# Two layers with attention on one core: TensorE's program order in the odd steps is turned round, and the value products of two steps are issued together

**Profile.** One profiled execution on the slowest core, in us unless ns is written; L12 is line 12 of the kernel. 1 busy time (PEld: TensorE's weight loads), 2 busy tenths in 40 slices (PEclk: granted clock), 3 DMA queues, 4 the chain that ended last, 5 costly groups with the idle time before them and its releaser, 6 DMA issues. The chain is left out here.

```text
span 2573.9 us, 43160 instructions
## 1 busy us (share of the span) xinstructions
PE 2449.1 (95%) x13984; PEld 1557.5 (61%) x13984; DVE 1767.6 (69%) x4221; ACT 1221.6 (47%) x3463; POOL 839.5 (33%) x1251
## 2 busy tenths in 40 slices
PE   5899999999999999998999999999999998999997
PEld 3556666656666666554556555555555555788885
DVE  5777778787787777878487877868787877312222
ACT  2354544454444445455366656665655656211111
POOL 2343433444443344333143444433333434000000
PEclk9999999999999999997999999999999998999998
DMA  9233221212232222122222122322212142701000
GB/s 348 87 116 100 99 83 63 103 60 98 83 107 83 70 79 83 63 84 102 99 95 100 55 76 91 116 67 79 99 41 88 67 161 91 274 33 70 37 17 37
DMA packets 101613, 238.34 MB, mean 93 GB/s; under 512 B 19688, under 2 KB 23784, under 8 KB 96784
## 3 DMA queue, kind: packets, MB, share of 16 engines
q1 hardware_dynamic: 101392, 235.60, 25.7%
HBM read 155.28 MB, written 80.30 MB: 92 GB/s over the span
## 5 line engine op out<-in xcount | busy, mean ns | idle before, releaser
L348 POOL TENSOR_SCALAR lay_w<-lay_w,lay_rs 128x128 f32<-128x128 f32 (+3 forms) x1024 | 684.7, 678 | 1287.5 <-DVE lay_rs L301 1286.7
L335 ACT ACTIVATE lay_w<-bank,lay_nmax 128x128 f32<-128x128 f32 (+3 forms) x1024 | 540.5, 528 | 840.1 <-DVE lay_nmax L288 833.5
L288 DVE TENSOR_REDUCE lay_nmax<-bank 128x1 f32<-128x128 f32 (+3 forms) x1024 | 492.6, 482 | 376.9 <-PE bank L238 374.6
L250 PE MATMUL bank<-all_ident,lay_w 128*128 128x128 f32 x2560 | 471.3, 285 | 12.2 <-ACT lay_pt L318 8.7
L250 PEld LDWEIGHTS bank<-all_ident,lay_w 128*128 128x128 f32 x2560 | 294.9, 142 | 240.0 <-issue 159.6
L649 DVE SCALAR_TENSOR_TENSOR lay_lut_w<-lay_eq,lay_lut,lay_lut_w 128x528 f32<-128x528 bf16 x480 | 413.5, 861 | 1.7
L318 ACT ACTIVATE lay_pt<-bank 128x128 f32<-128x128 f32 (+3 forms) x768 | 319.6, 416 | 67.4 <-PE bank L250 66.8
L1657 PE MATMUL bank<-lay_f_h,lay_f_w 128*128 128x512 f32 (+1 forms) x1056 | 256.2, 395 | 0.0
L234 PE MATMUL bank<-lay_kt,lay_qt 64*128 64x128 f32 (+3 forms) x1024 | 237.6, 489 | 15.3 <-ACT lay_w L335 13.8
L1657 PE MATMUL bank<-lay_m_h,lay_m_wqkv 128*128 128x512 f32 x768 | 236.2, 422 | 0.0
L234 PE MATMUL bank<-lay_m_kt,lay_m_qt 32*128 32x256 f32 (+3 forms) x1024 | 228.0, 483 | 3.3 <-ACT lay_w L335 3.0
(11 more groups left out here) (157 smaller groups left out, 3052.8 us busy)
## 6 DMA issues: line engine op xcount, KB each, us to landing
h_work<-lay_hh SPq DMA_DIRECT2D x60, 512.0 KB, 3.0
lay_h<-h_work SPq DMA_DIRECT2D x15, 2048.0 KB, 8.0
x_work<-lay_x SPq DMA_DIRECT2D x24, 1024.0 KB, 4.7
lay_x<-x_work SPq DMA_DIRECT2D x24, 1024.0 KB, 5.9
w_work<-lay_lut_w SPq DMA_DIRECT2D x32, 528.0 KB, 3.1
lay_f_w<-w_work SPq DMA_DIRECT2D x11, 1536.0 KB, 12.0
lay_m_h<-h_work SPq DMA_DIRECT2D x8, 2048.0 KB, 8.0
lay_lut_w<-in_idx_dram SPq DMA_DIRECT2D x32, 264.0 KB, 2.8
```

The costliest lines, as they stand in the source:

```text
L250: mm = pe.transpose(self.bank[self.TURNED[u % len(self.TURNED)]][:, to * P:(to + 1) * P], self.w[:, u % self.WR, m * P:(m + 1) * P], self. ...
L288: dve.tensor_reduce(self.nmax[:, u % self.SMALL:u % self.SMALL + 1], self.scores(u)[:, 0:n * P], AX, ALU.max, negate=True).then_inc(self.s ...
L335: act.activation(self.w[:, u % self.WR, 0:n * P], self.scores(u)[:, 0:n * P], ACT.Exp, bias=self.nmax[:, k:k + 1], accum_out=self.sums[:, ...
L348: pool.tensor_scalar(w, w, self.rs[:, k:k + 1], 1.0, ALU.mult, ALU.mult).then_inc(self.s_norm, 1)
```

**Old kernel.**

| | before |
|---|---|
| median of 3 runs | 2577.93 us (2572.36 to 2586.91) |
| profiled execution, its own time | 2575.81 us |
| its span | 2573.9 us |
| PE busy | 2449.1 us (95%), 13984 matmuls |
| DVE busy | 1767.6 us (69%) |
| ACT busy | 1221.6 us (47%) |
| POOL busy | 839.5 us (33%) |
| granted TensorE clock, mean | 0.981 |
| chain that ended last | nearly all on PE: L1657 10%, L666 5%, L234 1%, L250 1% |

**Reference program.**

```python
def layer(x, c, wmod, attn, ffn):
    sa, ca, ga, sb, cb, gb = modulation(silu(c) @ wmod)
    h = layernorm(x) * (1 + ca) + sa
    x = x + gate(ga) * attn(h)
    h = layernorm(x) * (1 + cb) + sb
    return x + gate(gb) * ffn(h)

# layer 0, attn: 32 query heads of 64, 8 key heads, RoPE, causal (lower)
# layer 0, ffn:  an attention too: 16 heads of 32, causal, 4 x 512 tokens
# layer 1, attn: 16 heads of 32, mask above the diagonal (upper)
# layer 1, ffn:  silu(h @ gate) * (h @ up) @ down, INTER = 1376, weights lut[idx]
probs = softmax(q @ k.T / sqrt(d) + mask); out = probs @ v
```

**Patch.** The body of TensorE's step loop is cut into four functions, with nothing altered inside them. In even steps the order is scores, turn, side; in odd steps it is side, turn, values of this step, values of the next step. The other engines' programs are as they were, and so are all waits.

```diff
-            for step in steps:
-                gi, gs = gqa_at(step)
...
+            def scores(step):
...
+            def values(step):
...
+            def turn(step):
                 u = fl.unit_at(step - fl.LAG)
                 if u is not None:
                     fl.pe_turn(pe, u)
+
+            def side(step):
...
+            for step in steps:
+                if step % 2 == 0:
+                    scores(step)
+                    turn(step)
+                    side(step)
+                else:
+                    side(step)
+                    turn(step)
+                    values(step)
+                    values(step + 1)
```

More of the change, by code:

```diff
@@ L1890, in _ @@
                     fl.pe_turn(pe, u)
+            def side(step):
+                gi, gs = gqa_at(step)
+                it, s = heads_at(step)
                 if gi is not None:
@@ L1916, in _ @@
                         norm.pe(pe, q, TURN_AT.index(s))
+            pe.wait_ge(s_const, 6)
+            first_mod()
+            for k in range(KT):
+                first.pe(pe, first_of(0), k)
+            first_cols()
+            pe.wait_ge(s_c0, 2)
+            for step in steps:
[8 more added lines that the diff above has]
+                    values(step + 1)
             for c in range(F_FILL, MLP + F_LAG):
```

**Effect.** The edit saved 0.74% of the run time.

The changed kernel takes 2558.96 us (median of 7 runs, 2554.26 to 2565.35), against 2577.93 us before (median of 7 runs as well, not of 3). The ratio is 0.9926, with a 95% interval of 0.9913 to 0.9938: 19 us faster. The profiled execution took 2554.26 us, its span is 2552.2 us, and its mean granted clock 0.976, where it was 0.981.

What follows compares the result with a forecast made beforehand. It took TensorE to bound the kernel. From 2577.9 us, 19 to 45 us gained at value products, zero elsewhere and 5 us for new waits gave 2538 to 2564; it predicted 2545 us, between 2515 and 2585.

Steps and rivals of the forecast that it cites:

- 5 us for new waits: In odd steps the later turn's copy delays the next maximum and exponential; TensorE has a whole pair of steps: 5 us.
- fewer changes between kinds of matmul: In TensorE's step loop no matmul is removed, only changes of kind at 192 value pairs: 19 to 45 us saved.
- TensorE alone sets the pace: Whole kernel: TensorE is busy 2449.1 of 2573.9 us, so a step costs its matmuls from start to start.
- the chain that ended last: Whole kernel: this chain was said to lie nearly all on TensorE, supporting TensorE as the bound; no separate size.
- The size of a pair's gain: At 192 pairs of value steps, entering and leaving value products once, not twice, saves 0.10 to 0.235 us each.
- the entry behind the masks: Masks take 0.22 us before a value product, 0.12 before a turn, so entering value products costs 0.10 us more.
- the rest of the value product: Value products take 0.215 us per 128 columns and 0.135 over; part should be the way back to whole-array turns.
- The price of zero for pairs of steps without value products: In 320 pairs without values, joined side work and a turn before scores cost zero, error 0.05 us each, 16 us.
- the strongest way to a slowdown: In 320 pairs without values, late odd turns make scores wait 0.2 us: 64 us against 32; slower by over 0.5%: 0.16.

**Why the prediction was nearly right: two sizes off, in opposite directions.**

The prediction was 2545 us with a range of 2515 to 2585, which also holds the time before; measured were 2558.96 us. Its sum was a gain of 19 to 45 us at the value products, nothing elsewhere, and 5 us for new waits. The gain was far larger and the new waits were too. That their difference still fell near the forecast is luck.

- **That fewer changes between kinds of matmul save time was right; that TensorE alone sets the pace held in part.** With the same 13984 matmuls its busy time fell from 2449.1 to 2378.0 us, but in the first attention (heads of 64) the length hardly followed. The prediction also named the chain that ended last. On the page before, that chain covers 16% of the span on TensorE and 1% on VectorE, its longest pieces in the MLP, so it says little of the attention. The value products cut the array into column parts, the scores into row parts; turns and projections use all of it. The Trainium skill, page "TensorEngine Tiling (Array Packing)", section "Key Properties", says that changing the tiling mode drains TensorE. The trace is in line with it and has a price: a value product starts 0.22 us after the masks start, a turn 0.12 us.
- **The size of a pair's gain, predicted as 0.10 to 0.235 us for each of 192 pairs (19 to 45 us), was too small: it is 0.5 us where no new wait arises.** Four pairs of steps with two joined value products went from 15.01 to 14.00 us, and eight steps of the first attention from 17.82 to 16.88. The sum had only the entry behind the masks and the rest of the value product. It lacked what stood in front: a projection of three matmuls took 0.88 to 0.97 us in front of a value product and 0.78 in front of a turn. One in front of the scores took 0.88. Two projections with a turn between them took 2 x 0.78 = 1.56, where the joined six take 1.47. A value product now leads straight into scores. Against this, a turn took about 0.17 us longer in front of scores or value products than in front of a projection (0.20 and 0.04 us for one matmul, 0.31 and 0.14 for two); it is paid once per pair of steps.
- **Not all of that gain reached even the busy time.** 192 times 0.5 is 96 us, an estimate; TensorE's busy time fell by 71.1. Part of the rest is waiting inside groups: the scores over 256 columns at 1431.07 us took 1.40 us where 0.70 is usual. Part is a lower granted clock (0.976 for 0.981). How much each is was not taken apart.
- **The price of zero for pairs of steps without value products was right.** One takes 3.11 us where it took 3.12: what the joined projections save, the dearer turn in front of the scores takes back.
- **The 5 us for new waits were far too little: TensorE's idle time rose by 49 us, from 124.8 to 174.2.** This is why the kernel gained 19 us and not about 70. In the first attention busy time fell by 53.0 us and idle time rose by 51.9. The prediction looked for the danger at the scores, as waits for maximum and exponential, and saw in them the strongest way to a slowdown, to 2610 us. Those waits stood at 16.8 us and went to 17.5. The step that failed is to have followed only the turn and the scores, not the side work that moves ahead in the odd steps. It finds the bank it writes to not yet read out: 39.6 us of waits for ScalarE's copies of turned q and k, where there were 1.1, and 14.3 us for VectorE's gate product, where there were 3.7. Or it finds its input not ready: 15.4 us for GpSimd's sum for k, where there were 5.2.
- **The main cause of the small gain is VectorE's lateness in steps 19 to 29 of each 32-step iteration of the first attention, met by side work that now comes earlier.** Those steps hold the output projections, the turns of q and k, and lookup terms for VectorE. Its busy share in them was 86% before the change (18.74 of 21.84 us), not much over the 80% of the other steps; what counts is who waits for it there. Three measurements show it. With the old order put back in steps 18 to 30 alone, the kernel took 2535.73 us, 23 us less than the changed one, and TensorE's idle time fell from 174.2 to 133.5 us. With ScalarE's copy of turned q and k moved a step ahead, its waits of 39.6 us vanished, but the wait for VectorE's product rose from 14.3 to 50.6 us and only 13 us were gained. With most of VectorE's lookup left out, the changed order took 2421.43 us and the old one 2492.92: a distance of 71.5 us in place of 19, and in the first attention alone 40.0 us in place of 1.1. Moving ScalarE's copy in the kernel before gave nothing (2580.55 us), so the 13 us belong to the new order.
- **ScalarE passes VectorE's lateness on.** In the changed kernel its copy of a turned k tile stands behind an exponential that waited 3.21 us for VectorE's maximum. The Trainium skill, page "TensorE: Matmul & The Clock Gate", section "Architectural detail: the array is 16× 32×32, not 1× 128×128", calls ScalarE's queue strictly first in, first out; the trace agrees, since the copy starts at 1047.23, behind the exponential of 1046.77, though TensorE had begun to write its tile at 1044.59.
- **Both halves of the change are not worth the same.** With value products joined but the odd step's side work left behind its turn, the kernel took 2548.82 us; with the step turned round but the value products left apart, 2572.89 us. Joining is the gain. Letting the side work go ahead of the turn as well costs 10 us on top of joining. Pairing alone is not free of new waits either: TensorE was idle for 165.2 us in it, 52.2 of them in front of the turns of the probabilities, for their copies. What makes those was not tried.

**What to carry to other kernels.**

When work is reordered on the engine that bounds a kernel, list for each moved group what it waits for, buffers being freed too, and not only who waits for it: a mean load of 69% on another engine hides stretches where it is late. Price a change of kind from start to start in all four neighbourhoods (entered from and left to), since a pair's gain was here more than twice the most that one kind of boundary showed. If the new order pays in most steps and stalls in some, use it only where it pays: the new order everywhere but in 13 of the 32 steps of each iteration of the first attention took 2535.73 us, less than either pure order (2558.96 and 2577.93).

**What the runs showed of the hardware that was not expected.**

A short wait can cost a second time, through TensorE's clock. In the changed kernel it stood idle for 2.10 us until 1103.64 us, and the granted clock fell (length, then busy time and instructions of PE, PEld, DVE, ACT, POOL, then granted clock, DMA share, GB/s):

```profile
1102.00:1103.00 1.00, 0.00 (x0) 0.00 (x0) 1.00 (x3) 0.00 (x0) 0.90 (x3) 1.00 1.00 375
...
1104.00:1105.00 1.00, 1.00 (x7) 1.00 (x6) 0.00 (x0) 0.67 (x3) 0.00 (x0) 0.50 0.66 252
1105.00:1106.00 1.00, 1.00 (x5) 0.67 (x5) 0.29 (x1) 0.97 (x2) 0.00 (x0) 0.50 0.04 14
...
1107.00:1108.00 1.00, 1.00 (x8) 0.81 (x7) 0.96 (x4) 0.09 (x1) 0.00 (x0) 1.00 0.00 0
```

A clock of 0.50 is 1.2 GHz; the scores over 384 columns that began at 1105.54 took 1.59 us there, against 0.92 at the full 2.4 GHz. The mean clock of the profiled runs, 0.981 before and 0.976 after, is a difference of about 13 us of full-speed time (0.005 of 2552 us; an estimate, as part of it falls on idle stretches). Among the seven runs of the changed kernel the two fastest, 2554.26 and 2557.35 us, had the highest clock, 0.976, and the slowest, 2565.35 us, the lowest, 0.971. But with the old order put back in steps 18 to 30 the idle time fell to 133.5 us and the clock stayed at 0.976, so the waits of those steps are not what lowers the mean; which waits do was not found. The page "TensorE: Matmul & The Clock Gate" of the Trainium skill, section "What's actually happening", says that the gate knows only these two levels; the two whole microseconds at 0.50 agree.

Before the weight loads of the turns, the weight-load engine (PEld) had stood idle for 159.6 us on "issue" in the kernel before, and for 14.4 us after. In the changed kernel no turn follows a value product. So a turn behind a value product seems to show as a weight load that starts late. Whether that is the cause of what the change of kind costs or only goes with it was not tried.

One more was unexpected: cutting VectorE's lookup took 48 us from the busy time of TensorE in the old order (2449.1 to 2400.7 us) and 52 us in the new one (2378.0 to 2326.2). The busy time holds some waiting. In the group of scores over 512 columns of heads of 64 the page's busy time fell from 90.4 to 74.5 us with one matmul hardly shorter (652 and 645 ns on average), the kernel before having a group that took 1.33 us where 1.13 is usual. How much of the 48 us is such waiting inside groups, and how much the clock (0.981 and 0.985), was not taken apart.

GpSimd got faster without an edit of its own. With most of VectorE's lookup left out, its scaling of rows took 603 ns on average where it had taken 678 (1024 operations of the same shapes, old order). What the two engines share was not tried.
